# Two blocks of seven unread matmuls in idle stretches of a decoder layer's front

**Profiler page.** One profiled execution on the slowest core, in us unless ns is written; L12 is line 12 of the kernel. 1 busy time (PEld: TensorE's weight loads), 2 busy tenths in 40 slices (PEclk: granted clock), 3 DMA queues, 4 the chain that ended last, 5 costly groups with the idle time before them and its releaser, 6 DMA issues.

```text
span 349.3 us, 6994 instructions
## 1 busy us (share of the span) xinstructions
PE 332.2 (95%) x1813; PEld 220.3 (63%) x1838; DVE 298.6 (85%) x862; ACT 285.2 (82%) x532; POOL 296.0 (85%) x503
## 2 busy tenths in 40 slices
PE   8999859999999999999999998999999999999896
PEld 7456525664766667766676664766576757566555
DVE  2877733983999899999999998999899999998994
ACT  1689966999869994899869995799849986888885
POOL 1886997999998999989999988888989888786785
PEclk9999978999999999999999999999999999999999
DMA  7985578492487879689798599769936576248343
GB/s 262 423 262 85 122 134 266 90 176 53 109 156 93 176 129 241 136 143 211 168 185 205 94 223 197 155 132 164 239 79 115 117 135 126 47 89 199 62 120 123
DMA packets 132264, 54.49 MB, mean 156 GB/s; under 512 B 124672, under 2 KB 126336, under 8 KB 131840
## 3 DMA queue, kind: packets, MB, share of 16 engines
q1 hardware_dynamic: 132224, 54.04, 71.6%
HBM read 19.40 MB, written 4.21 MB: 68 GB/s over the span
## 4 chain that ended last, share of the span: by engine, by line
PE 48%; POOL 15%; ACT 10%; DVE 10%; issue 9%; DMA 5%; SPq 2%; ACTq 0%; DVEq 0%; POOLq 0%
PE b_bank L1204 6%; PE b_bank L1206 6%; PE b_bank L1205 6%; PE d_bank L1437 4%; PE g_bank L1417 4%; PE u_bank L1417 4%; PE a_bank L1204 3%; PE a_bank L1206 3%; PE a_bank L1205 3%; POOL b_p L710 2%; PE a_bank L1288 2%; POOL p L706 2%; POOL c L745 2%; DMA b_p16T<-b_p 2%; ACT a_p L989 2%
## 5 line engine op out<-in xcount | busy, mean ns | idle before, releaser
L1091 ACT ACTIVATE c_work<-g_bank,c_tanh_scale 128x512 f32<-128x512 f32 x52 | 35.4, 681 | 16.2 <-PE g_bank L1417 14.6
L710 POOL TENSOR_TENSOR b_p<-b_p 128x512 f16<-128x512 f32 x32 | 37.1, 1165 | 3.4 <-ACT b_p L1000 2.9
L1684 DVE TENSOR_TENSOR c_work<-c_work,u_bank 128x512 f32<-128x512 f32 x52 | 35.3, 679 | 2.6 <-PE u_bank L1417 2.2
L1204 PE MATMUL b_bank<-c,b_p16T 128*128 128x256 f16 x128 | 34.9, 273 | 1.5 <-DMA b_p16T<-b_p 1.5
L1689 DVE SCALAR_TENSOR_TENSOR c_work<-c_work,g_bank 128x512 f32<-128x512 f32 x50 | 33.8, 676 | 2.8 <-ACT c_work L1091 2.6
L706 POOL TENSOR_TENSOR p<-a_p,p 128x512 f16<-128x512 f32 x28 | 32.4, 1168 | 3.6 <-ACT p L945 3.6
L1206 PE MATMUL b_bank<-c,b_p16T 128*128 128x256 f16 x128 | 34.9, 273 | 0.0
L1205 PE MATMUL b_bank<-c,b_p16T 128*128 128x256 f16 x128 | 34.9, 273 | 0.0
L1417 PE MATMUL u_bank<-upT,xqT 128*128 128x512 bf16 x102 | 31.3, 380 | 1.5 <-DVE c_work L1684 0.7
L1417 PE MATMUL g_bank<-gateT,xqT 128*128 128x512 bf16 x99 | 30.6, 380 | 1.9 <-ACT xqT L1068 1.0
L1437 PE MATMUL d_bank<-downT,c_half 128*128 128x256 bf16 x240 | 31.2, 273 | 1.0 <-DVE x_all L1694 0.5
(11 more groups left out here) (367 smaller groups left out, 1108.4 us busy)
## 6 DMA issues: line engine op xcount, KB each, us to landing
ctx_raw<-in_ctx SPq DMA_DIRECT2D x8, 512.0 KB, 4.1
x_all<-in_x SPq DMA_DIRECT2D x7, 512.0 KB, 4.1
a_xT_raw<-in_x_t SPq DMA_DIRECT2D x7, 512.0 KB, 4.9
out<-x_all SPq DMA_DIRECT2D x7, 512.0 KB, 3.0
r_bc<-r_rows SPq DMA_DIRECT2D x7, 256.0 KB, 3.8
c_work<-in_w_up SPq DMA_DIRECT2D x1, 1024.0 KB, 10.2
c_half<-in_w_down SPq DMA_DIRECT2D x1, 1024.0 KB, 12.0
c_work<-in_w_gate SPq DMA_DIRECT2D x1, 1024.0 KB, 13.8
```

The lines of the kernel that those rows point to most:

```text
L710: pool.tensor_tensor(b_p16[:, t, S:2 * S], b_p[:, t, :], b_p16[:, t, 0:S], ALU.subtract).then_inc(b_p_los, 1)
L1091: act.activation(gate_tile(j, n), gu_bank("g", j, n), ACT.Silu if (n, j) in SILU else ACT.Tanh, scale=c_tanh_scale[:, j // 2:j // 2 + 1]). ...
L1204: pe.matmul(dst, l_hi, r_hi, start=first, stop=False)
L1684: dve.tensor_tensor(h_tile(j // 2, n)[:, (j % 2) * HALF:(j % 2 + 1) * HALF], gate_tile(j, n), gu_bank("u", j, n), ALU.mult).then_inc(hs, 1)
```

**Timings so far.**

| | before |
|---|---|
| median of 3 runs | 350.08 us (348.96 to 350.42) |
| profiled execution, its own time | 351.09 us |
| span in the profile | 349.3 us |
| TensorE (PE) busy | 332.2 us, 95% |
| VectorE, ScalarE, GpSimd busy | 298.6, 285.2, 296.0 us |
| chain that ended last: PE, POOL, ACT, DVE, issue | 48%, 15%, 10%, 10%, 9% |
| granted TensorE clock, mean of the span | 0.99 |
| the same from 46 to 48, 48 to 54, 54 to 56 us | 0.96, 0.50, 0.83 |

**Task.**

```python
def reference(x, ctx_1024, mask_BxS2_bk0, ...):
    ...
    x = x + _L0_attn_ref(_layernorm(x, axis=-1), ...)    # one head of 128: q, k, v, softmax(q k / sqrt(128)) v, w_o
    x = x + _L0_xattn_ref(_layernorm(x, axis=-1), ctx_1024, mask_BxS2_bk0, L0_xattn_W, L0_xattn_b)
    x = x + _L0_ffn_ref(_layernorm(x, axis=-1), ...)     # gate, up (1024 wide) and down, ternary weights, rounded inputs
    return x

def _L0_xattn_ref(x, y, y_mask, W, b):
    x_proj = jax.nn.relu(jnp.einsum('bih,oh->bio', x, W) + b)
    y_proj = jax.nn.relu(jnp.einsum('bjh,oh->bjo', y, W) + b)
    scores = jnp.einsum('bih,bjh->bij', x_proj, y_proj)
    scores = jnp.where(y_mask[:, None, :], -jnp.inf, scores)
    alpha = jax.nn.softmax(scores, axis=-1)
    matched_seq = jnp.einsum('bij,bjh->bih', alpha, y)
    return matched_seq
```

**Patch.** A helper `keep_warm` multiplies the tile of ones by itself seven times into a bank that is about to be written. TensorE calls it ahead of its wait for the squares of context 2, and ahead of its wait for the low parts of the transposed sequence 0, in each case after a wait for the bank to be read out. Nothing reads the results; the next matmul with `start=True` overwrites them. For every sequence, the wait for the bank in `sum_squares` now stands ahead of the wait for the squares.

```diff
+KEEP_WARM = 7
...
+            def keep_warm(bank):
+                for _ in range(KEEP_WARM):
+                    pe.matmul(bank[:, 0:P], ones[:, :], ones[:, :], start=True, stop=True)
+
             def sum_squares(n):
-                pe.wait_ge(c_squares, c_rank(n))
                 if A_BEFORE["SS", n]:
                     a_read(*A_BEFORE["SS", n])
+                if n == 2:
+                    keep_warm(a_bank("SS", n))
+                pe.wait_ge(c_squares, c_rank(n))
                 pe.matmul(a_bank("SS", n)[:, 0:1], ones[:, :], c_ss[:, n:n + 1], start=True, stop=True).then_inc(c_sums, 1)
...
                 elif step[:2] == "XP":
                     if n == 0 and t == 0:
                         pe.wait_ge(W_split, 1)
+                        a_read(*A_BEFORE["H", 1])
+                        keep_warm(a_bank("H", 1))
                     pe.wait_ge(b_los, b_lo_rank("XT1", n))
```

**Effect.** The edit hardly moved the run time (-0.46%).

The kernel now takes 349.01 us (median of 11 runs, 348.18 to 349.62); the kernel before took 350.42 us (11 runs, 348.96 to 352.89). The ratio is 0.9954, with a 95% interval of 0.9936 to 0.9973: faster by 0.46%, or 1.6 us, with 0.9 to 2.2 us inside the interval. The profiled execution took 348.19 us, with a span of 346.4 us.

The account below looks back on a forecast made before the run. TensorE was held short of inputs, with its clock halved over XP. XP1 would end at 50.4 + 2.5 = 52.9 us instead of 54.0, most of it reaching the end: 350.1 - 1.0 = 349.1; predicted 349.0 us, range 347.5 to 350.6.

Parts of the forecast that it names:

- the twelve XP matmuls run at full clock instead of half: XP matmuls after the transposes: 48.91 to 53.98 us before, 0.42 us each; at full clock the twelve need about 2.5 us.
- what seven matmuls of ones cost: Each added block on TensorE: about 3.4 us, or 3.0 if a little faster, from six taking 2.93 us at the start.
- the first block was to hold back the sum of squares by 0.5 us: First block, 42.5 to about 45.7 us, delays the sum of squares by some 0.5 us and the transposes by 0.2.
- XP0 was to start 1.4 us late: Second block, from near 47.2 us, ends near 50.4, though XP0's input is there at 48.9: 1.4 us late.
- the overrun the forecast described: Second block ahead of XP0 ends near 50.4 us, 1.4 us after XP0's input is there.
- The scores start about 1.1 us earlier.: First score product behind XP: can start about 1.1 us earlier, as XP1 ends at 52.9 instead of 54.0 us.
- GpSimd's split follows directly on ScalarE's copy: Ahead of the first score product: XP1's split follows ScalarE's copy directly, so scores can gain XP1's about 1.1 us.
- the matmuls of H behind XP would end no later than the split: TensorE behind XP1: the matmuls of H also go faster, but end no later than GpSimd's split of XP1; no size given.
- With TensorE never idle the clock stays up.: TensorE through both blocks up to XP: never idle, so the granted clock stays at 1.00 instead of falling to 0.50.
- Most of the gain reaches the end.: Behind the front, TensorE is busy 95% and on half the chain: about 1.0 us arrives, though a later transfer wait can take some.
- The strongest way to the other side: Clock falls anyway, second block at half speed, XP0 3 us late, about 352.5 us; slower by over 0.5% had chance 0.09.

**Why the forecast of the time held while its steps did not.**

The forecast was 349.0 us, 1.1 us under the 350.1 us then known for the kernel before; 349.01 us was measured, 1.6 us faster than before by the ratio of the runs. The direction and the cause held; three of the sizes under it did not.

**The main cause: the twelve XP matmuls run at full clock instead of half.** Before, the granted clock is 0.50 (1.2 GHz) from about 47.8 to 54.6 us, and XP takes 5.07 us; after, it is 1.00 (2.4 GHz), and XP takes 2.60 us. With the blocks left out and only their waits kept, the clock fell again, XP took 4.80 us and the time was that of before (ratio 1.0004, 0.9977 to 1.003). With the first block alone XP took 2.59 us and the ratio was 0.9957 (0.9931 to 0.9984); with the second alone 2.59 us and 0.9932 (0.9912 to 0.9951). In those two traces either block is enough. But only with both did every execution stay at full clock: the mean granted clock was 0.999 or 1.000 in all 11, while it was 0.990 or 0.995 in four of the ten with the first block alone, and 0.994 or 0.995 in all four with the second. The Trainium skill, in "TensorE: Matmul & The Clock Gate", Part 1: The HAM clock gate, puts it so: "the default state is throttled, and activity releases the throttle." By that rule, the traces agree, and in both directions: in the trace with the first block the clock did not fall, and with the second alone it fell near 44.4 us and came back near 47.8 us, after TensorE had worked on from 44.5 us without a pause.

**The step that failed: what seven matmuls of ones cost.** The forecast took 3.4 us for a block, from the six at the start of the kernel that take 2.93 us. In mid-kernel, where the blocks stand, seven take 1.73 us. The six at the start run at half the pace (one record in 0.23 us against 0.11), though the granted clock is shown as 1.00 there. From this term came two more errors: the first block was to hold back the sum of squares by 0.5 us, and XP0 was to start 1.4 us late. In fact 0.83 and 0.26 us of idle time were left behind the blocks, so neither delayed anything. With fourteen matmuls in each block, 3.12 us long, XP0 did start 1.18 us later than with seven: that is the overrun the forecast described. The first score product then started 0.47 us later, so 1.48 of the 1.95 us were still there; yet the gain at the end was no longer clear of noise (ratio 0.9991, 0.9965 to 1.0017). Why the end lost more than the 0.47 us isn't shown; in the one trace, 1.4 us go at a wait for a transfer.

**"The scores start about 1.1 us earlier."** By scores the first score product is meant, which comes behind XP. It starts 1.95 us earlier, counted from the last matmul ahead of the change (this stretch, the front, took 14.57 us before and 12.62 after). XP itself gains 2.47 us and starts 0.13 us sooner; 0.65 us of these 2.60 are lost on GpSimd. The forecast said that GpSimd's split follows directly on ScalarE's copy. At half clock it does; at full clock the split waits for GpSimd's own queue, which works without a pause. With one step of 1.97 us moved out of its way, the front became 0.70 us shorter again, 11.92 us; the same move in the kernel without blocks brought 0.07 us. The forecast was right that the matmuls of H behind XP would end no later than the split: after the change TensorE idles 0.80 us between them. It overlooked that in the kernel before they ran right up to the first score product at 56.89 us, so that there TensorE's own queue held it as long as the split did:

```profile
56.70 0.38 PE L1206 MATMUL u_bank<-p16T,v16T 128*128 128x512 f16 x1
```

**"With TensorE never idle the clock stays up."** It stayed up, but the condition wasn't needed: after the change TensorE is idle for 0.83, 0.32 and 0.26 us, and with the first block alone for 1.91 us in one piece, at a granted clock of 1.00 in the traces.

**"Most of the gain reaches the end."** The interval of the measured gain, 0.9 to 2.2 us, holds the 1.95 us of the front, and it would hold 1.1 us as well, so the runs fit this step without proving it. In the traces with seven matmuls in a block the lead is the same to 0.25 us for the next hundred microseconds. Near 215 us it moves again, by 1.5 us forward or 0.3 us back, at the wait for one transfer, which is 1.5 us in the kernel before and missing in the profiled kernel after. So the two profiled spans, 2.9 us apart, overstate the change, and what happens behind 200 us differs from execution to execution.

**The strongest way to the other side**, that small matmuls with weight loads between them would not hold the clock, didn't come: seven of them were enough. The plainest sign is the trace with the second block alone, where nothing but transposes, the small sum and matmuls of ones ran between 44.5 and 47.8 us, and the clock came back to 1.00 over them.

That 349.0 us met 349.01 us so closely is luck. The gain was put too low, at 1.1 us where 1.6 was measured, and the time of before that it was taken from was too low as well: 350.1 us in the three runs then known, 350.42 us in the eleven. The two errors work against each other. Within the gain, too, one error covers another: the front gave 1.95 us instead of 1.1, and less of it was seen at the end than the forecast took.

**What to carry to other kernels.**

Where a granted clock of 0.50 stands over matmuls that lie on the chain, unread matmuls in the idle time ahead of them can give back half of their time (5.07 to 2.60 us here), and they cost nothing as long as they end before the awaited input comes. With twice as many they ran over, and no gain in the whole time was left that is clear of noise. One block of the two gave as much by the median, but not the full clock in every execution; compare the mean granted clock of all executions, and not that of the profiled one alone. Take the cost of such a filler from rows in the same clock state, not from the start of the kernel. Then look at which engine releases the next step: it was GpSimd's queue that set how much of the 2.6 us was passed on.

**What was not expected of the hardware.**

- No idle stretch ahead of the falls near 45 us was longer than 2.5 us, and the clock fell all the same. In the kernel before it fell in the second of two, 2.44 and 1.91 us with transposes and a small sum between them; with the second block alone it fell in the first, 2.50 us long. With either of them kept whole and the other filled in part, XP ran at full clock in the traces.
- The fall does not come at a fixed place: near 47.8 us in the kernel before, 46.4 with the waits alone and 44.4 with the second block alone, while TensorE's work was the same and the last matmul of K began within 0.7 us in all three (42.32, 42.10 and 41.66 us). Once down, it stays down for a while under unbroken work: in the kernel before it is back near 54.6 us, 5.7 us after XP began, and with the second block alone 3.3 us after TensorE took up its work at 44.5 us.
- TensorE runs at half pace at first, although the granted clock is shown as 1.00, and when the full pace begins differs from execution to execution. The sums of the weights are the same code in every kernel. In the profiled execution before, records that start at 5.77 us still come at the slow pace; in that after they are fast from 4.9 us on. The kernel before first, then the one after:

```profile
5.77 1.06 PE L1450 MATMUL u_bank<-b_p,ones 128*128 128x128 f32 x4
```

```profile
4.88 0.61 PE L1459 MATMUL d_bank<-b_p,ones 128*128 128x128 f32 x4
```

This doesn't explain the 0.37 us by which the execution after was ahead at the last matmul of K: with the second block alone the pace was slow for as long as in the kernel before (records from 5.15 us still take 1.06 us), and that matmul came 0.66 us ahead. Where the lead comes from is open. The same page of the Trainium skill, "TensorE: Matmul & The Clock Gate", Part 1, says that the point at which the fast pace begins varies from run to run of one kernel; by that rule, the traces agree, with 4.9 us in one and over 5.8 us in the other.
